# A cross-attention and gated low-rank attention kernel: inputs and output laid out by the host

**Profile.** One profiled execution on the slowest core, in us unless ns is written; L12 is line 12 of the kernel. 1 busy time (PEld: TensorE's weight loads), 2 busy tenths in 40 slices (PEclk: granted clock), 3 DMA queues, 4 the chain that ended last, 5 costly groups with the idle time before them and its releaser, 6 DMA issues.

```text
span 650.2 us, 23583 instructions
## 1 busy us (share of the span) xinstructions
PE 602.8 (93%) x9754; PEld 435.3 (67%) x9754; DVE 471.2 (72%) x1253; ACT 327.6 (50%) x655; POOL 209.2 (32%) x323
## 2 busy tenths in 40 slices
PE   5628999999999999999999999999999999999995
PEld 2416777777777776666667667667766776676784
DVE  4835888888888887778777777576757666675753
ACT  4614788778888876645443332342333233323351
POOL 6422455554445533333212211220222022112010
PEclk9957999999999998999999999999999999999999
DMA  7994789989999887575687458546844774476111
GB/s 185 257 268 126 185 232 241 238 230 247 232 234 243 226 223 198 161 181 150 180 208 176 131 109 206 145 117 153 195 144 101 183 173 136 106 190 157 39 38 33
DMA packets 131511, 113.43 MB, mean 174 GB/s; under 512 B 17805, under 2 KB 113997, under 8 KB 128333
## 3 DMA queue, kind: packets, MB, share of 16 engines
q1 hardware_dynamic: 131206, 111.88, 67.6%
q10 hardware_dynamic: 198, 0.05, 0.1%
HBM read 64.05 MB, written 46.14 MB: 169 GB/s over the span
## 4 chain that ended last, share of the span: by engine, by line
PE 80%; DVE 5%; issue 5%; ACT 4%; DMA 3%; SPq 1%; POOL 1%; ACTq 0%; DVEq 0%
PE ps_s L1083 19%; PE ps_av L1117 10%; PE ps_s L1103 8%; PE ps_a L1022 5%; PE ps_a L1023 4%; PE ps_av L1126 3%; PE ps_a L1051 3%; PE ps_a L1066 3%; PE ps_a L1018 3%; PE ps_a L1012 2%; PE ps_a L1045 2%; PE ps_a L1030 2%; PE ps_a L1052 2%; PE ps_a L1067 2%; PE ps_a L987 2%
## 5 line engine op out<-in xcount | busy, mean ns | idle before, releaser
L633 ACT ACTIVATE prob<-ps_s 128x512 f32<-128x512 f32 x256 | 144.2, 598 | 113.7 <-PE ps_s L1103 112.4
L778 DVE TENSOR_REDUCE mx<-ps_s 128x8 f32<-128x512 f32 x256 | 164.9, 687 | 10.6 <-PE ps_s L1083 7.2
L1083 PE MATMUL ps_s<-kbd,qst 96*64 96x128 bf16 x2048 | 143.6, 294 | 12.1 <-ACT mxT L618 7.7
L1083 PEld LDWEIGHTS ps_s<-kbd,qst 96*64 96x64 bf16 x2048 | 104.3, 124 | 54.9 <-issue 37.3
L1103 PEld LDWEIGHTS ps_s<-qst,kbd 102*128 102x128 bf16 x2048 | 85.9, 117 | 44.1 <-issue 39.1
L1103 PE MATMUL ps_s<-qst,kbd 102*128 102x64 bf16 x2048 | 91.9, 199 | 11.2 <-DMA qst<-mxT 10.7
L453 POOL CAST qpart<-q_rest 128x512 bf16<-128x512 f32 x32 | 19.5, 610 | 226.7 <-DVE q_rest L756 226.7
L1117 PEld LDWEIGHTS ps_av<-prob,vbd 128*18 128x18 f32 x4096 | 60.3, 98 | 35.4 <-issue 21.1
L1117 PE MATMUL ps_av<-prob,vbd 128*18 128x64 f32 x4096 | 82.1, 221 | 0.5 <-issue 0.3
L808 DVE TENSOR_TENSOR att<-ps_av,rden 64x128 f32<-64x128 f32 x256 | 73.9, 289 | 4.8
L640 ACT COPY av_sb<-ps_av 128x512 f32<-128x512 f32 x64 | 37.5, 586 | 64.4 <-PE ps_av L1117 64.0
(11 more groups left out here) (125 smaller groups left out, 910.6 us busy)
## 6 DMA issues: line engine op xcount, KB each, us to landing
kbd<-k_parts_dram SPq DMA_DIRECT2D x64, 384.0 KB, 6.8
qst<-q_parts_dram SPq DMA_DIRECT2D x96, 256.0 KB, 5.5
k_parts_dram<-kpart SPq DMA_DIRECT2D x32, 384.0 KB, 2.6
q_parts_dram<-qpart SPq DMA_DIRECT2D x32, 384.0 KB, 3.2
k_parts_dram<-kpart SPq DMA_DIRECT2D x32, 256.0 KB, 2.8
x<-in_x_dram SPq DMA_DIRECT2D x16, 256.0 KB, 6.4
ctx_sb<-in_ctx_dram SPq DMA_DIRECT2D x16, 256.0 KB, 6.4
k_parts_dram<-kpart SPq DMA_DIRECT2D x32, 128.0 KB, 2.7
```

The source lines that it names most:

```text
L633: nc.scalar.activation(prob[n % 4].rearrange("p h t -> p (h t)"), s2[n % 2][:], ACT.Exp).then_inc(exp_ok, 1)
L778: nc.vector.tensor_reduce(mx[:].rearrange("q b (g j p) -> q g j b p", g=4, p=2)[:, g, :, :, couple], s1[unit % 2][:].rearrange("q (j b k) ...
L1083: last = nc.tensor.matmul(s1[unit % 2][S * a:S * a + S, 128 * j:128 * j + 128], qst[c.r][0:ROWS, h, p, :], kbd[c.r][0:ROWS, h, :, p], star ...
```

**Timings so far.**

- time, median of 3 (lowest, highest): 656.19 us (654.14, 657.72)
- profiled execution, its span: 651.91 us, 650.2 us
- TensorE (PE) busy: 602.8 us, 93%
- VectorE (DVE) busy: 471.2 us, 72%
- ScalarE (ACT) busy: 327.6 us, 50%
- GpSimd (POOL) busy: 209.2 us, 32%
- DMA moved: 113.43 MB, mean 174 GB/s, 131511 packets
- packets under 512 B, under 2 KB: 17805, 113997
- chain that ended last, by engine: PE 80%, DVE 5%, issue 5%, ACT 4%, DMA 3%

**Task.**

```python
# layer 1: q from layernorm(x), k and v from ctx
qp, kp, vp = (relu(einsum('bnd,od->bno', t, W)) for t, W in ((q, Wq), (k, Wk), (v, Wv)))
A = softmax(8 ** -0.5 * einsum('bqhd,bkhd->bhqk', qh, kh))
x = x + einsum('bhqk,bkhd->bqhd', A, vh)
# layer 2, on h = layernorm(x)
logits = relu(h.mean(1) @ gw1.T + gb1) @ gw2.T + gb2       # 8 experts, top 2, softmax
def svd_moe(x, Wm, U, S, V, b):                            # for q, k, v and o
    return x @ Wm.T + sum_k gates[k] * ((x @ V[k].T) * S[k]) @ U[k].T + b
x = x + svd_moe(attention(svd_moe(h, q..) * 8 ** -0.5, svd_moe(h, k..), svd_moe(h, v..)), o..)
```

**Modification.** The host lays the arrays out before the launch. ctx comes as `ctx_across`, features by tokens for each chunk; the 15 matrices come as one array `weights`, features by name by output, already turned and, for `wq`, `qW` and `qU`, with their columns ordered by head; x and the output are in the order of the chunks, so that a partition's four pairs lie side by side (2 KB) in DRAM; the six vectors of one number per partition are the columns of one array. On the chip the turns of ctx, of the weights and of `gw1` and their copies are gone; `cross_keys` moves to where `turn_ctx` stood, and the ctx loads write `cT` directly. The 12 later matrices are loaded by one DMA behind the loads of chunk 2, and not ahead of them. The scaling by `SCALE` is done by ScalarE on three matrices in place. The output tiles have a buffer of their own.

```diff
@@ SyncE
-            def load_ctx(c):
-                if after(c.n - 1):
-                    sp.wait_ge(cT_ps, c.n - 1)
-                sp.dma_start(ctx_sb[c.k][:], c_d[c.c].rearrange("(r j) f -> r j f", j=NP)).then_inc(d_ctx[c.k], 16)
-                sp.dma_start(x1[:, c.c * NP:c.c * NP + NP, :], x_d[:, c.c * NP:c.c * NP + NP, :]).then_inc(d_x[c.k], 16)
+                sp.dma_start(x1[:, c.c * NP:c.c * NP + NP, :], x_rows[c.c].rearrange("r (p f) -> r p f", f=D)).then_inc(d_x[c.k], 16)
...
             def load_cT(c):
-                sp.wait_ge(d_z[c.c % 2], c.c // 2 * 16 + 16)
-                sp.wait_ge(v_ps, c.n - 2)
-                sp.dma_start(cT[c.r][:], zd[c.c]).then_inc(d_cT[c.r], 16)
+                if c.layer == 1:
+                    sp.wait_ge(d_z[c.c % 2], c.c // 2 * 16 + 16)
+                if after(c.n - 2):
+                    sp.wait_ge(v_ps, c.n - 2)
+                sp.dma_start(cT[c.r][:], zd[c.c] if c.layer else ctx_across[c.c]).then_inc(d_cT[c.r], 16)
...
-                sp.dma_start(o_d[:, c.c * NP:c.c * NP + NP, :], osb[c.k][:]).then_inc(d_out[c.k], 16)
+                sp.dma_start(out_rows[c.c].rearrange("r (p f) -> r p f", f=D), osb[c.k][:]).then_inc(d_out[c.k], 16)
...
-            load(Chunk(0))
-            for n in range(3):
-                weight(n, d_w3)
-            load(Chunk(1))
+            sp.dma_start(wT[:, 0:3, :], weights[:, 0:3, :]).then_inc(d_w3, 16)
+            load_x(Chunk(0))
+            load_cT(Chunk(0))
+            load_x(Chunk(1))
+            load_cT(Chunk(1))
             load_x(Chunk(2))
-            for n in range(3, NW):
-                weight(n, d_w)
-            load_ctx(Chunk(2))
+            load_cT(Chunk(2))
             load_x(Chunk(3))
-            gate_vectors()
             put_k(Chunk(0))
...
             get_k(Chunk(2))
             get_q(Chunk(2))
-            bias_vectors()
-            rank_vectors()
+            sp.dma_start(wT[:, 3:NW, :], weights[:, 3:NW, :]).then_inc(d_w, 16)
+            vectors()
             load_x(Chunk(5))
@@ ScalarE
-            first_weights()
+            act.wait_ge(d_w3, 16)
+            scale_weights("wq")
             ahead_apply(Chunk(0), range(NP))
             for j in range(3):
                 c = Chunk(j)
-                ctx_turned(c)
+                first_part(c, "k")
                 x_turned(c)
-                if j == 2:
-                    other_weights()
-                first_part(c, "k")
                 first_part(c, "q")
...
             for s in STEPS:
                 exps(a, 0)
-                if of(p, 0):
-                    ctx_turned(p)
                 exps(a, 1)
                 if of(p, 0):
+                    first_part(p, "k")
                     x_turned(p)
...
-                if of(p, 0):
-                    first_part(p, "k")
                 exps(a, 2, 3)
...
                 if s.g == 8:
+                    scale_weights("qW", "qU")
@@ TensorE
-            def turn_ctx(c):
...
-                for p in range(NP):
-                    last = nc.tensor.transpose(pa[1][:, 128 * p:128 * p + 128], ctx_sb[c.k][:, p, :], ident[:])
             def cross_keys(c):
-                pe.wait_ge(cT_ok, c.c + 1)
+                pe.wait_ge(d_cT[c.r], c.w * 16 + 16)
+                if after(c.n):
+                    pe.wait_ge(k_r, c.n)
+                if after(c.c - 4):
+                    pe.wait_ge(zT_ok, c.c - 4)
                 nc.tensor.matmul(pa[1][:], W("wk"), cT[c.r][:], start=True, stop=True).then_inc(k_ps, 1)
...
-            pe.wait_ge(d_w3, 48)
-            first_weights()
-            pe.wait_ge(w_done, 3)
+            pe.wait_ge(d_w3, 16)
             for j in range(3):
                 c = Chunk(j)
-                turn_ctx(c)
+                cross_keys(c)
                 turn_x(c)
-                cross_keys(c)
+                if j == 0:
+                    pe.wait_ge(w_done, 1)
                 cross_queries(c)
-                if j == 1:
-                    other_weights()
                 if j < 2:
                     values(c, c)
...
-            nc.tensor.transpose(s2[1][:, 0:GH], gw1_nat[:], ident[0:GH, 0:GH]).then_inc(w_ps, 1)
             maxT(Chunk(0))
...
             for s in STEPS:
                 shifted(a, 0)
                 shifted(a, 1)
                 if of(p, 0):
-                    turn_ctx(p)
+                    cross_keys(p)
                     turn_x(p)
...
                 if t is not None and s.g > 0:
                     scores(t, 6)
                     scores(t, 7)
-                if of(p, 0):
-                    cross_keys(p)
```

More of the change, by code:

```diff
@@ L45, in __init__, with xattn_ffn_kernel @@
         self.w = n // RING
+NAMES = ["wq", "wk", "wv", "qW", "kW", "vW", "oW", "qV", "kV", "vV", "oV", "qU", "kU", "vU", "oU"]
+NW = len(NAMES)
 def after(value):
     return value > 0
-def xattn_ffn_kernel(nc, x, ctx_in, wq, wk, wv, gw1, gb1, gw2, gb2,
-                     qWm, qU, qS, qV, qb, kWm, kU, kS, kV, kb,
-                     vWm, vU, vS, vV, vb, oWm, oU, oS, oV, ob, out):
+def xattn_ffn_kernel(nc, x_rows, ctx_across, weights, columns, gw1_across, gb1, gw2_across, vb, ob, out_rows):
     f32, bf16 = mybir.dt.float32, mybir.dt.bfloat16
     ALU, ACT, AX = mybir.AluOpType, mybir.ActivationFunctionType, mybir.AxisListType
-    x_d = x.rearrange("(p b) t f -> (b t) p f", b=2)
-    c_d = ctx_in.rearrange("(c n) t f -> c (n t) f", c=NC)
-    o_d = out.rearrange("(p b) t f -> (b t) p f", b=2)
     qpd = [nc.dram_tensor(f"q_parts_dram{k}", [PARTS, 2, DH, H, TOK // 2], bf16, kind="Internal").ap() for k in range(2)]
@@ L71, in xattn_ffn_kernel @@
     zd = nc.dram_tensor("z_dram", [NC, D, TOK], f32, kind="Internal").ap()
[L73 to L77, removed]
     Q_SECOND = (1, 2, 1)
-    BY_HEAD = ("wq", "qW", "qU")
-    SCALED = ("wq", "qW", "qU")
     WI = {n: i for i, n in enumerate(NAMES)}
[L82 to L85, removed]
     with ExitStack() as st:
@@ L102, in xattn_ffn_kernel @@
         prob = [prob_all[:, j] for j in range(4)]
-        w_nat = prob_all[:].rearrange("p j h t -> p (j h t)")[:, 0:NW * D].rearrange("p (n f) -> p n f", n=NW)
         zT = [sb(f"zT{k}", [128, TOK]) for k in range(2)]
@@ L108, in xattn_ffn_kernel @@
         identb = sb("identb", [128, 128], bf16)
-        ctx_sb = [sb(f"ctx_sb{k}", [128, NP, D]) for k in range(2)]
+        osb = [sb(f"osb{k}", [128, NP, D]) for k in range(2)]
         xn = [sb(f"xn{k}", [128, NP, D]) for k in range(2)]
@@ L142, in xattn_ffn_kernel @@
             xvs[p] = xn[k][:].rearrange("e p f -> e (p f)")
-        attT, xo, osb = fT, z, ctx_sb
+        attT, xo = fT, z
         vb_bc = sb("vb_bc", [128, D])
         ob_bc = sb("ob_bc", [128, D])
-        qb_c = sb("qb_c", [128, 1])
+        col = sb("columns", [128, 6])
+        qb_c, kb_c, s_col = col[:, 0:1], col[:, 1:2], col[:, 2:6]
         qbs_c = sb("qbs_c", [128, 1])
-        kb_c = sb("kb_c", [128, 1])
-        s_col = sb("s_col", [128, 4])
-        gw1_nat = sb("gw1_nat", [GH, D])
         gw1T = sb("gw1T", [128, GH])
@@ L174, in xattn_ffn_kernel @@
         mT_ps = s1[0][:, 0:128].bitcast(bf16).rearrange("p (b c) -> p b c", b=2)
-        d_w3, d_w, d_vec, d_gate = sem("d_w3"), sem("d_w"), sem("d_vec"), sem("d_gate")
-        d_x, d_ctx = sem2("d_x"), sem2("d_ctx")
+        d_w3, d_w, d_vec = sem("d_w3"), sem("d_w"), sem("d_vec")
+        d_x = sem2("d_x")
         d_qput, d_kput = sem2("d_qput"), sem2("d_kput")
@@ L189, in xattn_ffn_kernel @@
         d_ones = [sem(f"d_ones{k}") for k in range(RING)]
-        w_ps, w_done = sem("w_ps"), sem("w_done")
+        w_done, qb_done = sem("w_done"), sem("qb_done")
         ln_mv, ln_rs, ln_x = sem("ln_mv"), sem("ln_rs"), sem("ln_x")
         l2_mv, l2_rs, l2_z = sem("l2_mv"), sem("l2_rs"), sem("l2_z")
-        xT_ps, xT_ok, cT_ps, cT_ok = sem("xT_ps"), sem("xT_ok"), sem("cT_ps"), sem("cT_ok")
+        xT_ps, xT_ok = sem("xT_ps"), sem("xT_ok")
         ln_ve, l2_ve = sem("ln_ve"), sem("l2_ve")
@@ L242, in _, with vectors @@
         def _(sp):
[L243 to L253, removed]
+            def vectors():
+                sp.dma_start(gw1T[:], gw1_across).then_inc(d_vec, 16)
                 sp.dma_start(gb1_c[:], gb1[:, None]).then_inc(d_vec, 16)
-                sp.dma_start(gw2T[0:GH, :], gw2.rearrange("e g -> g e"), allow_slow_non_contiguous=True).then_inc(d_vec, 16)
-                sp.dma_start(gw2T[GH:GH + 1, :], gb2[None, :]).then_inc(d_vec, 16)
-            def bias_vectors():
+                sp.dma_start(gw2T[:], gw2_across).then_inc(d_vec, 16)
+                sp.dma_start(col[:], columns).then_inc(d_vec, 16)
                 sp.dma_start(vb_bc[:], vb[None, :].broadcast_to([128, D])).then_inc(d_vec, 16)
                 sp.dma_start(ob_bc[:], ob[None, :].broadcast_to([128, D])).then_inc(d_vec, 16)
[L262 to L268, removed]
             def load_x(c):
@@ L288, in store_z @@
                 sp.dma_start(zd[c.c], zT[c.k][:]).then_inc(d_z[c.k], 16)
```

(100 more changed lines are left out.)

**After the run.** Change in run time: +0.61%.

| | before | after |
|---|---|---|
| time, median of 20 (lowest, highest) | 656.38 us (652.16, 660.04) | 660.48 us (655.6, 664.96) |
| ratio of after to before, 95% interval | | 1.0061 [1.0034, 1.0088] |
| profiled execution, its span | 651.91 us, 650.2 us | 660.11 us, 658.4 us |
| TensorE (PE) busy | 602.8 us | 601.0 us |
| ScalarE (ACT) busy | 327.6 us | 319.2 us |

A forecast was written before the change was run, and what follows sets the result against it. The prediction took TensorE to bound the cross-attention chunks from 66 to 355 us. Its terms, 8 us of turns, 1 and 2 us at the start, sum to about 11 us off 656.2: 645 us, between 639 and 652.

The forecast's parts named there:

- TensorE bounds that stage, and work taken off it shortens the run nearly one for one: Cross-attention chunks, 66 to 355 us: TensorE busy 282.1 of 289 us, VectorE 237.0, ScalarE 197.4, so TensorE is the bound.
- 13 x 0.63 = 8 us: Cross-attention chunks: four turns of ctx removed from TensorE's queue in each of 13 chunks, 0.63 us a chunk, 8 us off.
- I expect no new wait: Cross-attention chunks: ctx loads write the ring of turned tiles directly, a whole step ahead of use, so no wait is added.
- The start: 3 us forecast: Up to 48.5 us, bound otherwise than by TensorE: about 1 us from the first weights, 2 us from the maxima's transfer.
- the maxima's transfer would get 2 us shorter: The start's 8.77 us transfer, DMA engines full: 768 KB of weights leave the queue's front and x's rows are longer; 2 us.
- The 1 us from the first weights: The start: turns of the first weights leave the chain, but x's statistics and VectorE's memsets still hold it; about 1 us.
- The second layer: Second layer: nothing changes on TensorE; longer rows in the last store are worth about 0.3 us.
- The rival, 660 us: Start: 768 KB lands ahead of the maxima's transfer, TensorE idles longer at lower clock, gain lost; 660 us, slower given 0.03.

**Why the prediction was wrong.**

The prediction was 645 us, between 639 and 652; measured were 660.5 us against 656.4 before, 0.6% slower. A step, below, is one pass of the main loop; a turn is a transposition by TensorE.

**The main cause of the loss is the place of `cross_keys`, the keys' projection.** The change did not only remove the four turns of ctx; it moved `cross_keys`, 0.94 us of TensorE's queue, to where the turns (0.47 us) had stood, ahead of the last two groups of scores for the next chunk. A loop hangs on those scores: VectorE takes their maxima, splits them, makes k's rest, two sets of statistics, q's rest, the division and two more maxima, and only then may TensorE go on with the scores of the chunk after that. In the regular steps of the first layer this loop became the bound: 15.39 us a step, 15.15 before. With `cross_keys` and ScalarE's copy of its result put back alone, the step is 14.74 us and the time 655.8 us (ratio to before 0.9987 instead of 1.0061): 4.7 us less, where the whole loss was 4.1. With `cross_keys` moved early in the old kernel, and nothing else, the step is 16.28 us and the time 668.8 us. The weights' late load is not the cause: put back early, the ratio was 1.0052.

**"TensorE bounds that stage, and work taken off it shortens the run nearly one for one": the step that failed.** It read TensorE's 282 busy of 289 us as a bound with room under it. By the steps' lengths the VectorE loop stood at an estimated 14.92 us (15.39 less the 0.47 that the scores now start later) under TensorE's 15.15, 0.23 us of room, and the prediction gave no price to the one move in TensorE's order, though it was in the diff. Without that move the regular step does gain 0.41 us of the 0.47 taken out of the queue.

**"13 x 0.63 = 8 us": mis-sized too.** The 0.63 us is the span in which four pipelined turns overlap their neighbours; the queue moves on by 0.47 us (148.47 to 148.94 us in the old trace). The 0.41 us that a regular step gained with `cross_keys` late are 5 us over the 13 chunks, not 8.

**"I expect no new wait": wrong for a second reason, which the diff does not show at all.** TensorE's instructions come by DMA in packets of 16 KB, one for 256 instructions, and in the traces a packet begins later where the DMA engines are full: on average 3.0 us behind its boundary at a DMA share of 1.0 or more, and at the boundary at a share under 0.5. A boundary is here the instruction at which the next packet is first needed. Taking instructions out moves the boundaries against the bursts of data. In step 2 of every run with the new layout and the shorter program, a packet began 5.6 to 6.4 us behind its boundary, TensorE stood for 1.8 to 2.4 us, and then ran for some us at the lower clock. 82 instructions whose result nobody uses, added to the version with `cross_keys` late, took that stall away: step 2 from 18.0 to 14.75 us, and 651.1 us in all, ratio 0.9937 [0.9908, 0.9967]. Step 2's 3.3 us are shown in the traces; by time alone the intervals with and without the 82 instructions still touch, and that version's step 0 also ended 1.8 us earlier, which is not put down to them. Shorter rows for x did not remove the stall (ratio 0.9992), so the rows' length is not its cause.

**The start: 3 us forecast, none came.** The estimate that the maxima's transfer would get 2 us shorter without the twelve weight loads ahead of it failed. It took 9.48 us instead of 8.77, and between 8.67 and 10.63 in the other runs, with the weights early 9.61; what sets it stays open. The 1 us from the first weights failed as well: the maxima were copied 1.17 us later (38.97 against 37.80 us). The prediction had no term for the rate of TensorE there. The first eight matmuls of the values took 2.08 us where they had taken 1.16 in the old kernel; 2.05 us is what eight of them took behind the stall, at the lower clock. In the new kernel TensorE's matmuls run at this lower rate until about 27 us, and in the old one until about 13.5 us; these are also the times at which the trace's record of the clock begins. What the rate costs shows between two versions that are alike up to there, the one with `cross_keys` late and the one with the 82 instructions, which stand behind the maxima: the same two matmuls of the queries took 2.07 us at 19.91 us in the first and 1.12 us in the second, and the maxima were copied at 38.83 and 37.91 us. Why the rate rises later with the new layout, at 19 to 27 us in six traces against 12 and 13.5 us in two with the old, stays open.

**The second layer: right for its steps, not for the end.** From step 13 on the steps are equal to 0.03 us (22.22 and 22.21 us for step 20). But behind the last step the profiled execution of the new kernel took 15.35 us where the old one's took 13.00, with the same 42 matmuls at a granted clock of 0.78 instead of 1.00. All six versions with the new layout took 14.55 to 15.39 us there, and both with the old one 13.00, so this is a loss of the new kernel too; its cause stays open. The last store did get shorter by the 0.3 us forecast (2.78 to 2.51 us from the end of VectorE's last instruction to the end of the span).

**The rival, 660 us, had the right size and the wrong cause.** It saw the start's order give back the gain, but put it down to the 768 KB of weights landing ahead of the maxima, and with these loaded early again the transfer still took 9.61 us and the run 658.6 us.

**The 15.5 us between forecast and result,** roughly, by medians: 4.7 us are the place of `cross_keys` (660.5 to 655.8), 4.7 us lie between the versions without and with the 82 instructions (655.8 to 651.1), and no run takes the remaining 6 us apart: the two mis-sized terms, 3 us of turns and up to 3 us of start, and the 1.6 to 2.4 us lost behind the last step would more than make them up.

**What to carry to other kernels.**

When a diff removes work from a busy engine and also moves an instruction, price the move by the loop that hangs on what it now delays: measure from one step to the next how far behind the leading bound each other engine's loop runs, and treat 0.2 us of room as none. Where work shrinks, look for waits on "issue" in the middle of a group, and compare TensorE's instruction number at each; equal remainders by the number of instructions in a packet point to the program's length, not its work. A single added or removed group of instructions may then be worth some tenths of a per cent either way (here 655.8 against 651.1 us), so judge a change by the regular step as well as by the total.

**What the runs showed of the hardware.**

- TensorE's instruction packets (16 KB each, one for 256 instructions) start later while the DMA engines are full. At the stalls they ended 1.2 to 1.7 us ahead of the stalled instruction and had begun 2.7 to 6.9 us behind the boundary before, in stretches whose mean DMA share was 1.05 or more. That it is the data's packets that hold them up is the reading that fits; no run took the data away.
- A stall of 2.2 us cost more than itself: the mean granted clock was 0.76 and 0.82 in the two stretches of 4 us behind it, and 1.00 in the run without it, and the step was 3.3 us longer.
- Early in the kernel the mean granted clock is no guide: from 8 to 29.2 us it reads 1.00 in both kernels, while the same 8 matmuls took 2.08 us in one and 1.16 in the other. The trace's record of the clock begins at 27.4 us in the one and at 13.5 us in the other, and the matmuls' own lengths show the lower rate up to there.
- At the end, behind the last step, the same 42 matmuls were busy for 8.81 us at a granted clock of 0.78 and for 6.19 us at 1.00.
